# A fused convolution block on eight cores: out products and inverse transforms placed one by one between the pixel pairs

### Which function is being tuned?

```python
def _L0_conv_ref(x, fft_filter, w_in, w_dw, w_out):
    t = jnp.einsum('bchw,oc->bohw', x, w_in)
    tp = t.reshape(b, hid, hb, P, wb, P)
    tf = jnp.fft.rfft2(tp, axes=(3, 5))
    tf = tf * fft_filter[None, :, None, :, None, :]
    tp = jnp.fft.irfft2(tf, s=(P, P), axes=(3, 5))
    t = tp.reshape(b, hid, h, w)
    t = jax.lax.conv_general_dilated(t, w_dw, window_strides=(1, 1), padding='SAME', feature_group_count=hid, ...)
    x1, x2 = (t[:, :hid // 2], t[:, hid // 2:])
    g = jax.nn.gelu(x1, approximate=False) * x2
    return jnp.einsum('bchw,oc->bohw', g, w_out)
...
x = x + _L0_conv_ref(_gn(x), ...)
```

### What does the change do?

Out products and inverse transforms are no longer issued as a block once per part. `bank_jobs` gives each a slot behind one of the part's pairs, and TensorE and ScalarE walk the slots in the same order. Of a window's 12 out products 2, 4 and 6 now fall into parts 1, 2 and 3 (before: 4, 4 and 4). VectorE's place in its list of operations follows the share of TensorE's columns done (`tensor_share`) instead of the part number. `y` has a buffer for each third instead of two rotating ones, and the pixels are loaded two pairs at a time into a ring of six such units, where a part of four or five pairs was loaded into a ring of three. The stores stand elsewhere in the sync engine's program.

```diff
@@ -48,9 +48,11 @@
 GROUPS_X = OWN * PARTS + 2
 PC = NPAIR * EDGE
 MOST = NPAIR + 1
-XRING = 3
+UNIT = 2
+XRING = 6
 STRIP_PAIRS = PARTS * NPAIR + 1
 PAIRS = OWN * STRIP_PAIRS + 2 * NPAIR + 1
+UNITS = -(-PAIRS // UNIT)
 AHEAD = 3
 BXRING = AHEAD + 2
 TFRING = 2 * NPAIR + 1
@@ -101,6 +103,8 @@
 
 PRODUCT_LATER = {0: 1, NW - 3: 5}
 
+OUT_FROM = {1: 0, 2: 2, 3: 6}
+
 
 def win_strip(w):
     return WINDOWS[w][0]
@@ -133,9 +137,10 @@
     if not 0 <= w < NW:
         return []
     every = [(m, n) for m in range(KT) for n in range(len(chunks(w)))]
-
-    per = -(-len(every) // (PARTS - 1))
-    return every[per * (p - 1):per * p] if p else []
+    if p == 0:
+        return []
+    first, last = (len(every) * OUT_FROM.get(v, 12) // 12 for v in (p, p + 1))
+    return every[first:last]
 
 
 def products_before(w, p=0):
...
@@ -156,15 +161,51 @@
     return slice(0, mid) if h == 0 else slice(mid, win_rows(w))
 
 
+def bank_jobs(S, p):
+
+
+    g = S * PARTS + p
+    inverses = [("t", S, p, k) for k in range(KT)] if g < GROUPS_X else []
+    inverses += [("right", S)] if g < GROUPS_X and has_more(g) else []
+    outs = [("y", S - 1, m, c) for m, c in out_products(S - 1, p)]
+    slots = [[] for _ in range(MOST)]
+    if len(pairs_of(g + 1)) < NPAIR:
+        slots[1], slots[3] = inverses, outs
+        return slots
+    last = len(pairs_of(g + 1)) - 1
+    for i, name in enumerate(inverses):
+        slots[min(i, 2) if S else 1].append(name)
+    for i, name in enumerate(outs):
+        slots[max(0, last - (len(outs) - 1 - i))].append(name)
+    return slots
+
+
+COLUMNS = {"t": 4 * 3, "right": 5, "y": 20}
+PAIR_COLUMNS = 40
+
+
+def tensor_share(S, p, i):
+
+
+    work, until = 0, 0
+    for v in range(PARTS):
+        pairs = pairs_of(S * PARTS + v + 1)
+        for n in range(len(pairs)):
+            work += PAIR_COLUMNS
+            if (v, n) == (p, i):
+                until = work
+            work += sum(COLUMNS[job[0]] for job in bank_jobs(S, v)[n])
+        if (v, len(pairs)) == (p, i):
+            until = work
+    return until / work
+
+
 def _bank_uses():
 
...
     use, n = {}, 0
     for S in range(NW + 1):
         for p in range(PARTS):
-            g = S * PARTS + p
-            names = [("t", S, p, k) for k in range(KT)] if g < GROUPS_X else []
-            names += [("right", S)] if g < GROUPS_X and has_more(g) else []
-            names += [("y", S - 1, m, c) for m, c in out_products(S - 1, p)]
+            names = sum(bank_jobs(S, p), [])
             if (S, p) in SUMMED_AFTER:
                 w = SUMMED_AFTER[S, p]
                 names += [("taps", w, c) for c in range(len(chunks(w)))]
...
@@ -230,8 +269,8 @@
 
         t_buf = sb("t_buf", [P, 2, KT, SR + 2, TW])
         acc = sb("acc", [P, KT, SR, SIDE])
-        y = sb("y", [P, 2, SR, SIDE])
-        xt = sb("xt", [P, XRING, MOST, CH])
+        y = sb("y", [P, KT, SR, SIDE])
+        xt = sb("xt", [P, XRING, UNIT, CH])
         bx_hi = sb("bx_hi", [P, BXRING, CH], F32R)
...
@@ -360,26 +399,12 @@
             return USE["t", 0, 1, KT - 1] + 1 if w == 0 else t_whole(win_strip(w))
 
 
-        y_last = xt[:, (GROUPS_X - 2) % XRING, 0].rearrange("p (m c) -> p m c", m=KT)
+        y_last = xt[:, XRING - 1, UNIT - 1].rearrange("p (m c) -> p m c", m=KT)
 
         def y_of(w, m):
 
             rows, cols = area(w)
-            if w == NW - 1:
-                return y_last[:, m:m + 1]
-            if w >= NW - 4 and m == KT - 1:
-
-                return tmp[:, 0 if w == NW - 4 else 1, rows]
-            return y[:, (w + m) % 2, rows, cols]
-
-        def y_stored_before(w, m):
-
-            if w >= NW - 4 and m == KT - 1:
-                return 0, 0
-            if w > NW - 4:
-
-                return (w + m + NW - 4) % 2, NW - 3
-            return (0, w + 1) if m == KT - 1 else (m + 1, w)
+            return y_last[:, m:m + 1] if w == NW - 1 else y[:, m, rows, cols]
 
         def own(x, w, m):
 
...
@@ -415,16 +440,16 @@
                              (taps[:], w_dw.rearrange("(k p) o -> p k o", p=P))):
                 sp.dma_start(dst, src).then_inc(set_in, 16)
 
-            def load(g):
-
-                if g >= GROUPS_X:
+            def load(u):
+
+                if u >= UNITS:
                     return
-                if g >= XRING:
-
-                    sp.wait_ge(b_done, pairs_of(g - XRING)[-1] + 1)
-                pairs = NPAIR + has_more(g)
-                sp.dma_start(xt[:, g % XRING, 0:pairs].rearrange("p q c -> p (q c)"), x_px[g, :, 0:pairs * CH]
-                             ).then_inc(xt_in[g % XRING], 16)
+                if u >= XRING:
+
+                    sp.wait_ge(b_done, (u - XRING + 1) * UNIT)
+                pairs = min(UNIT, PAIRS - u * UNIT)
+                sp.dma_start(xt[:, u % XRING, 0:pairs].rearrange("p q c -> p (q c)"), x_px[u, :, 0:pairs * CH]
+                             ).then_inc(xt_in[u % XRING], 16)
 
             def store(w, m):
                 if not 0 <= w < NW:
...
@@ -468,17 +492,23 @@
                     sp.dma_start(ring[:, n % RING, piece], x_all[n // NCHUNK, n % NCHUNK, :, piece]
                                  ).then_inc(piece_in[n - IN_PIECES][i], 16)
 
-            for g in range(1, XRING):
-                load(g)
+            for u in range(2, XRING):
+                load(u)
+            u = XRING
             for S in range(NW + 1):
                 for p in range(PARTS):
-                    load(S * PARTS + p + XRING)
-                    if p == 0:
-                        store(S - 2, 2)
-                        if S == NW - 2:
+
+                    pairs = pairs_of(S * PARTS + p + 1)
+                    while u < UNITS and pairs and (u - XRING + 1) * UNIT <= pairs[-1] + 1 + AHEAD:
+                        load(u)
+                        u += 1
+                    if p < 2:
+                        store(S - 2, p + 1)
+                        if (S, p) == (NW - 2, 1):
                             load_late_x()
-                    elif p >= 2:
-                        store(S - 1, p - 2)
+                    elif p == 2:
+                        store(S - 1, 0)
+            store(NW - 1, 1)
             store(NW - 1, 2)
             for m in range(KT):
 
...
@@ -562,14 +592,14 @@
 
                 if n >= PAIRS:
                     return
-                g, q = part_of(n)
+                u, q = divmod(n, UNIT)
                 if q == 0:
-                    pe.wait_ge(xt_in[g % XRING], (g // XRING + 1) * 16)
+                    pe.wait_ge(xt_in[u % XRING], (u // XRING + 1) * 16)
 
                 wait(pe, lo_ready, n - F_BANKS + 1)
                 for k in range(KT):
...
@@ -704,14 +737,11 @@
                 for p in range(PARTS):
 
                     pairs = pairs_of(S * PARTS + p + 1)
-                    for n in pairs[:2]:
-                        through_mixing(n)
-                    inverse(S, p)
-                    for n in pairs[2:NPAIR]:
-                        through_mixing(n)
-                    outward(S, p)
-                    for n in pairs[NPAIR:]:
-                        through_mixing(n)
+                    for i, jobs in enumerate(bank_jobs(S, p)):
+                        if i < len(pairs):
+                            through_mixing(pairs[i])
+                        for job in jobs:
+                            bank_job(*job)
                     if (S, p) in SUMMED_AFTER:
                         sum_taps(SUMMED_AFTER[S, p])
 
...
@@ -958,10 +988,8 @@
                             task()
                         if i < len(pairs):
                             evacuate_rest(pairs[i] + AHEAD - 1)
-                        if i == 1:
-                            evacuate_inverse(S, p)
-                        if i == NPAIR - 1:
-                            evacuate_out(S, p)
+                        for job in bank_jobs(S, p)[i]:
+                            evacuate(*job)
 
         @block.vector
         def _(dve):
@@ -1177,6 +1205,8 @@
 
                         part = p + (i + 1) / (len(pairs) + 1)
                         done = (part - 1.4) / (PARTS - 1.4) if w == 0 else part / PARTS
+                        if 1 <= S < OWN:
+                            done = tensor_share(S, p, i)
                         until = max(at, int(len(ops) * done + 1e-6))
                         for op in ops[at:until]:
                             op()
```

More of the change, by code:

```diff
@@ L182 @@
 TMPS = 2
-TAPS_SLOT = (GROUPS_X - 3) % XRING
 def dma_taps(tile, w):
@@ L342, in tap_diag @@
         def tap_diag(tap):
-            return xt[:, TAPS_SLOT].rearrange("p q c -> p (q c)")[:, tap * P:(tap + 1) * P]
+            return xt[:].rearrange("p u q c -> p (u q c)")[:, tap * P:(tap + 1) * P]
         def tmp_rows(w, use):
@@ L442, in load_late_x @@
             def load_late_x():
-                for m in range(KT - 1):
+                for m in range(KT):
                     sp.wait_ge(stored[m], (NW - 3) * 16)
-                sp.wait_ge(g_ready, (NW - 3) * 2)
```

(110 more changed lines are left out.)

### Where does the old version spend its time?

One profiled execution on the slowest core, in us unless ns is written; L12 is line 12 of the kernel. 1 busy time (PEld: TensorE's weight loads), 2 busy tenths in 40 slices (PEclk: granted clock), 3 DMA queues, 4 the chain that ended last, 5 costly groups with the idle time before them and its releaser, 6 DMA issues.

```text
span 996.3 us, 10186 instructions; the slowest of 8 cores (977.3 to 996.3 us)
## 1 busy us (share of the span) xinstructions
PE 630.7 (63%) x3796; PEld 580.7 (58%) x3796; DVE 778.7 (78%) x840; ACT 427.5 (43%) x735; POOL 84.5 (8%) x95
## 2 busy tenths in 40 slices
PE   0000000000201999999879979998997988998997
PEld 0000000000101999999779869888987987987555
DVE  4778887888778257978788977787895976986987
ACT  0000000000100355668559748648757756866343
POOL 0000000000000000001311200200210200210001
PEclk9999999999999999999999999989997998999998
DMA  8999999999996122177798897696796696695379
GB/s 257 343 341 340 344 339 338 334 345 338 338 341 197 67 65 72 39 122 139 119 217 160 163 246 190 120 249 196 139 241 181 143 232 194 161 226 149 85 169 269
DMA packets 56740, 212.96 MB, mean 214 GB/s; under 512 B 27300, under 2 KB 29300, under 8 KB 36212
## 3 DMA queue, kind: packets, MB, share of 16 engines
q1 hardware_dynamic: 37732, 157.46, 48.0%
q0 software_dynamic: 18960, 54.86, 30.1%
HBM read 155.68 MB, written 25.17 MB: 182 GB/s over the span
## 4 chain that ended last, share of the span: by engine, by line
DMA 46%; PE 33%; DVE 10%; ACT 4%; issue 3%; POOL 2%; SPq 1%; POOLq 0%; ACTq 0%; DVEq 0%
DMA t_buf<-in_x_all 24%; DMA acc<-tmp 23%; DVE y L994 6%; PE ps L571 6%; PE ps L636 6%; PE ps L599 5%; PE ps L600 4%; PE ps L601 4%; POOL pool_s L526 2%; DVE acc L1071 2%; PE ps L686 2%; PE ps L584 1%; ACT tmp L843 1%; PE ps L667 1%; DVE mv L999 1%
## 5 line engine op out<-in xcount | busy, mean ns | idle before, releaser
L1071 DVE SCALAR_TENSOR_TENSOR acc<-t_buf,taps,acc 128x2048 f32<-128x2048 f32 (+4 forms) x218 | 373.0, 1720 | 31.1 <-DMA acc<-tmp 28.7
L571 PE MATMUL ps<-dft_s,xt 128*128 128x128 f32 x870 | 129.7, 288 | 260.9 <-DMA xt<-in_x_px 253.0
L994 DVE BATCH_NORM_STATS2 y<-t_buf 128x6 f32<-128x512 f32 x384 | 236.3, 680 | 58.8 <-DMA t_buf<-in_x_all 58.6
L571 PEld LDWEIGHTS ps<-dft_s,xt 128*128 128x128 f32 x870 | 123.7, 203 | 265.0 <-DMA xt<-in_x_px 254.2
L727 ACT ACTIVATE bx_hi<-ps 128x384 fp32r<-128x384 f32 x145 | 71.2, 491 | 279.5 <-PE ps L571 277.9
L599 PE MATMUL ps<-wi_hi,bx_hi 128*128 128x384 f32 x435 | 162.0, 372 | 4.1 <-DVE tf L1047 1.9
L600 PE MATMUL ps<-wi_lo,bx_hi 128*128 128x384 f32 x435 | 149.0, 343 | 0.0
L601 PE MATMUL ps<-wi_hi,bx_lo 128*128 128x384 f32 x435 | 148.9, 342 | 0.0
L1047 DVE TENSOR_TENSOR tf<-ps,fil 128x384 f32<-128x384 f32 x145 | 80.2, 553 | 52.1 <-PE ps L601 51.6
L636 PE MATMUL ps<-dftt_s,tf 128*128 128x128 f32 (+1 forms) x816 | 96.4, 274 | 0.7 <-DVE tf L1047 0.7
L636 PEld LDWEIGHTS ps<-dftt_s,tf 128*128 128x128 f32 x816 | 95.7, 192 | 1.1 <-DVE tf L1047 1.1
(11 more groups left out here) (75 smaller groups left out, 645.4 us busy)
## 6 DMA issues: line engine op xcount, KB each, us to landing
t_buf<-in_x_all SPq DMA_DIRECT2D x94, 1024.0 KB, 16.2
acc<-tmp POOLq DMA_DIRECT2D x30, 1024.0 KB, 8.9
xt<-in_x_px SPq DMA_DIRECT2D x25, 768.0 KB, 7.8
y<-in_x_own POOLq DMA_DIRECT2D x17, 1024.0 KB, 12.4
out<-y SPq DMA_DIRECT2D x17, 1024.0 KB, 7.6
xt<-in_x_px SPq DMA_DIRECT2D x9, 960.0 KB, 9.2
t_buf<-in_x_all SPq DMA_DIRECT2D x8, 256.0 KB, 13.5
out<-y SPq DMA_DIRECT2D x4, 512.0 KB, 4.9
```

Of the source, the lines that this page charges most:

```text
L571: mm = nc.tensor.matmul(dft_bank(n)[:, k * P:(k + 1) * P], xt[:, g % XRING, q, k * P:(k + 1) * P], dft_s[:], start=(k == 0), stop=(k == KT ...
L994: ins = nc.vector.bn_stats(bnst[:, at:at + 6], ring[:, n % RING, i * BN:(i + 1) * BN])
L1071: nc.vector.scalar_tensor_tensor(dst, src, weight, dst, ALU.mult, ALU.add).then_inc(tap[k], 1)
```

### What were the times without the change?

| what | value |
| --- | --- |
| time, median of 3 runs | 993.98 us (993.98 to 996.4) |
| the profiled execution | 998.06 us, span of its slowest core 996.3 us |
| busy: PE, DVE, ACT, POOL | 630.7, 778.7, 427.5, 84.5 us |
| chain that ended last, by engine | DMA 46%, PE 33%, DVE 10%, ACT 4% |
| DMA moved | 212.96 MB, mean 214 GB/s |

### What was predicted before the run?

The prediction took TensorE, nearly full in the second stage, as the bound, with 31.8 + 7.9 = 39.7 us idle. Some 15 us given back, less about 3 us for later additions: 994 - 12 = 982 us, range 964 to 1002 us.

### Did it help?

Slower: a run takes 5.2% more time than it did.

| what | before | after |
| --- | --- | --- |
| time, median (4 runs each, same chip) | 995.19 us | 1048.3 us |
| ratio to the kernel before, 95% interval | 1 | 1.0517 (1.0487 to 1.0547) |
| the profiled execution's span | 996.3 us | 1047.5 us |
| granted clock, over the eight cores | 0.971 to 0.981 | 0.952 to 0.971 |

The kernel became 53 us slower, 5.2%. In some executions of any of these kernels some cores run at a lower granted clock and the time is some per cent longer; a ratio leaves such executions out, a median in us does not. First the page's head of the kernel after: busy time, the chain that ended last, and the DMA issues (1,024 KB is one addition).

What follows compares the result with a forecast made beforehand.

Steps and rivals of the forecast that it cites:

- What bounds the stage: Second stage: TensorE's 31.8 us idle ahead of out products traced to ScalarE, waiting before GELU of tile 0 for the last tap.
- What stays in series: GpSimd's tap chain: taps 3 and 4 stay in series, their additions of x move later, tap 3 leaves perhaps 6 us later.
- which lets tap 4 land at about the time it lands now: Tap chain: tap 3 leaves later behind fewer transfers, might need 11 us instead of 15.77, so tap 4's landing hardly moves.
- about 3 us for later additions: Sum's deduction for x being added to y later: about 3 us off the some 15 us given back.
- early in part 3: When y 1 would be complete after the change; y 0 only in the middle of part 2.
- The GELU wait: ScalarE before GELU of tile 0 until the last DMA tap lands, 48.2 us over six windows: claimed to stay.
- What was to be given back: TensorE's idle time ahead of out products and forward transforms, 39.7 us: a third to a half returned, some 15 us.
- VectorE's pace: Parts that hold no out products: VectorE's operations no longer run ahead of TensorE; no separate size given.
- The other side: Tap chain starts later, transfers stay at 15 us: six windows grow about 1.5 us each, near 1003 us; slower 0.27.

### Why was the prediction wrong?

The main cause of the 53 us is the new distribution of the out products, 2, 4 and 6 instead of 4, 4 and 4: with that line alone put back the kernel took 1.0163 times the kernel before instead of 1.0517. It costs because it finishes y 0 and y 1 later, and GpSimd issues x into y 0 ahead of tap 3 and x into y 1 ahead of tap 4, in one program. From tap 0's issue to tap 4's landing a window took 61.6 us on average instead of 54.2 (56.6 us with that line put back), and from there to the next window's tap 0 it stayed at 22 us. With those two taps issued first, and the distribution left as changed, the kernel took 997.76 us (ratio 0.9948), and ScalarE's 70.0 us of waiting before GELU of tile 0 were gone from its list. That order also takes away what the kernel before lost by it: there it brought 966.11 us (0.9678). So the order does not make the change free; 2.7 points of cost remain, and 2.5 of them are the distribution again, by another way (0.9948 against 0.9699).

- What bounds the stage. The forecast said that TensorE's 31.8 us ahead of out products are not waits for a bank's evacuation but for ScalarE, held before GELU of tile 0 by the last DMA tap. Right: with both taps first in the kernel before, the time fell to 966.11 us (0.9678), ScalarE's wait vanished and TensorE's fell to 3.0 us.
- What stays in series. It said that the two taps stay in series and that their additions of x move later. Right as well. It put tap 3 some 6 us later; over six windows it left 13.5 us after tap 2 on average instead of 3.1, 10.4 us later.
- The step that failed: "which lets tap 4 land at about the time it lands now". Tap 3's transfer did become shorter, 12.6 us on average instead of 16.3, where 11 was foretold. But these 3.7 us do not pay for 10.4, and tap 4 got hardly faster: 14.0 us against 14.4. It landed 61.6 us after tap 0's issue instead of 54.2. The term of the sum that stood for this, "about 3 us for later additions", should have been some 7 us in each of six windows, 44 us in all, and the six strips went from 75.3 to 83.3 us each.
- The link that was underrated is tap 4 behind y 1. In the changed kernel GpSimd got past x into y 1 only 0.3 to 4.4 us before tap 3's landing let tap 4 go, so the two links end nearly together. With tap 3 alone moved ahead, tap 4 left right behind x into y 1, 45.5 us after tap 0 instead of 47.6, and the kernel still took 1042.62 us (1.0447); with both taps ahead it took 997.76. The forecast spoke of y 1 only as "early in part 3" and priced it at nothing beyond 3 us in all.
- The GELU wait was to stay "at a place where TensorE still has a little work in hand". It stayed and grew from 48.2 to 70.0 us, and TensorE had too little work in hand: its stalls before out products and transforms grew from 39.7 to 76.5 us.
- What was to be given back. 15 us of 39.7 us of TensorE's idle time were to come from the interleaving. With 4, 4, 4 and both taps first, that is with all else of the change in place, the kernel took 0.9699 of the time, against 0.9678 for the kernel before with the same order: no gain. Nor was there one in the written order, where 4, 4, 4 alone stayed at 1.0163.
- VectorE's pace was to keep it from running ahead of TensorE. Taken out it changed nothing: 1.0518 instead of 1.0517. The loads by two pairs and the third y buffer are not in the account either: no wait of TensorE for pixels stands in the list of waits after 310 us.
- The other side was named with its mechanism, the tap chain starting later, but priced at 1.5 us a window and 1003 us in all. It was 8 us a window. Nor do its own figures give 1.5 us: tap 3 leaving 6 us later, with transfers no shorter, is 36 us over six windows, and less the 15 us of the hoped gain that is still some 1015 us.

That the distribution's remaining 2.5 points with the taps first (0.9948 against 0.9699) come through GELU of tile 2 is only argued: ScalarE waited 47.0 us for VectorE there, 36.1 us with 4, 4, 4, and the 5 us a window that the distribution costs then lie between tap 4's landing and the next tap 0 (27.0 against 22.0 us). With VectorE's old pace that wait was 39.3 us and the time no shorter (0.9986), which speaks against it. TensorE's granted clock moved with all this: 0.83 in the stretch from 480 to 540 us after, with 42.02 of 60 us busy, and 0.97 before, with 50.36 busy. How much of the 53 us is clock was not separated. The same 3,796 matmuls kept TensorE busy for 639.3 us instead of 630.7, so by an estimate from these two the clock's direct part is some 9 us at most; what it did to the waits is not in that.

### What carries over to other kernels?

When work is moved later, follow its product to every in-order program that waits for it, and look at what stands behind that wait. Here a store's addition, off the critical path, stood ahead of a tap that was on it, and four calls in another order were worth 3.2 points in the kernel before (33 us) and 5.7 points in the kernel after. Try such a repair in the old kernel too: what it brings there is no part of the change's cost. A late transfer is priced by when it lands, chain by chain, not by how much faster it might run.

### What did the runs show of the hardware?

The same accumulating transfer of 1,024 KB took from 6.9 to 17.8 us from issue to landing, among the 60 of the two kernels' slowest cores. What else GpSimd had issued has a large part in it: with x into y 0 issued 2 to 4 us ahead of it, tap 3 took 15.3 to 17.8 us in the six windows of the kernel before, and 8.1 to 11.3 us once that addition was issued behind it. Here is the kernel before's chain with two of them, x into y 0 having left 2.1 us ahead of the first and x into y 1 ahead of the second:

```profile
872.36 16.85 DMA acc<-tmp
...
891.15 10.51 DMA acc<-tmp
```

And one of the kernel after's (tap 1 of a window), with no other transfer of GpSimd's queue issued in the 7 us, and a store of y issued 3 us ahead of it:

```profile
896.83 6.97 DMA acc<-tmp
```

So a median (9.7 us here) is no price for one link of a chain.

Taps 3 and 4 are in series because the program makes GpSimd wait for tap 3's landing before it issues tap 4, and both add into the same tile of `acc`; in the window shown above it stood 4.05 us for that before and 1.24 us after. The Trainium skill has the rule behind this wait: an accumulating DMA must wait for the semaphore of an earlier one on the same bytes ("DMA: Bandwidth & Descriptors", section "Rules for kernel authors"). No run here leaves the wait out.
